# A fused scan and gated feed-forward layer: one product of the gate stage formed for pairs of groups by seven inner products

**Trace summary.** One profiled execution on the slowest core, in us unless ns is written; L12 is line 12 of the kernel. 1 busy time (PEld: TensorE's weight loads), 2 busy tenths in 40 slices (PEclk: granted clock), 3 DMA queues, 4 the chain that ended last, 5 costly groups with the idle time before them and its releaser, 6 DMA issues.

```text
span 2806.7 us, 35279 instructions; the slowest of 8 cores (2797.0 to 2806.7 us)
## 1 busy us (share of the span) xinstructions
PE 2751.8 (98%) x12976; PEld 1254.9 (45%) x12976; DVE 1477.0 (53%) x1619; ACT 696.4 (25%) x810; POOL 176.2 (6%) x285
## 2 busy tenths in 40 slices
PE   4999999999999999999999999999999999999997
PEld 3544444444444444444444444444444444444443
DVE  3332456655555565565555556552215457656765
ACT  3343133333333333333333333320000100000000
POOL 1000000000000000000000000000000001100111
PEclk9999999999999999999999999999999999999999
DMA  8742145568786745554455655459891677666793
GB/s 197 199 160 82 65 94 165 143 154 192 171 163 166 182 131 146 141 148 144 129 159 149 150 137 160 129 189 304 279 313 56 211 219 178 189 244 183 187 242 45
DMA packets 205032, 469.59 MB, mean 167 GB/s; under 512 B 16672, under 2 KB 119360, under 8 KB 178880
## 3 DMA queue, kind: packets, MB, share of 16 engines
q1 hardware_dynamic: 129936, 247.50, 28.1%
q0 software_dynamic: 40464, 138.56, 20.7%
q10 hardware_dynamic: 34464, 81.28, 12.9%
HBM read 280.47 MB, written 165.97 MB: 159 GB/s over the span
## 4 chain that ended last, share of the span: by engine, by line
PE 94%; DMA 3%; DVE 1%; issue 1%; ACT 0%; SPq 0%; POOL 0%; DVEq 0%; ACTq 0%; POOLq 0%
PE ps L373 55%; PE ps L456 22%; PE ps L309 8%; PE ps L404 8%; DMA Wb<-t_scr 1%; DMA xp_scr<-xpr 1%; PE ps L295 1%; DMA xb<-x_full 1%; DMA win<-winT 0%; PE ps L284 0%; DVE Wb L911 0%; DVE stat L677 0%; DVE Wb L925 0%; DVE ot L952 0%; DVE vA L988 0%
## 5 line engine op out<-in xcount | busy, mean ns | idle before, releaser
L456 PE MATMUL ps<-Wb,Fs 128*128 128x512 f16 x3136 | 679.3, 380 | 4.7 <-DVE vA L988 4.1
L456 PEld LDWEIGHTS ps<-Wb,Fs 128*128 128x128 f16 x3136 | 307.0, 98 | 377.0 <-issue 9.1
L373 PE MATMUL ps<-X,wr 128*128 128x512 f16 x2048 | 452.7, 379 | 0.0
L373 PE MATMUL ps<-T,wop 128*128 128x512 f16 x2048 | 452.5, 379 | 0.0
L373 PE MATMUL ps<-X,wop 128*128 128x512 f16 x2048 | 452.5, 379 | 0.0
L373 PEld LDWEIGHTS ps<-X,wop 128*128 128x128 f16 x2048 | 200.4, 98 | 241.6
L373 PEld LDWEIGHTS ps<-X,wr 128*128 128x128 f16 x2048 | 200.2, 98 | 241.8 <-issue 0.7
L373 PEld LDWEIGHTS ps<-T,wop 128*128 128x128 f16 x2048 | 200.3, 98 | 241.6 <-issue 0.2
L309 PE MATMUL ps<-X,win 128*128 128x512 f16 x1024 | 233.8, 382 | 1.3 <-ACT X L485 1.3
L373 PE MATMUL ps<-T,wr 128*128 128x512 f16 x1024 | 231.5, 379 | 0.0
L848 DVE TENSOR_TENSOR sA<-sA,ps 128x1024 f32<-128x1024 f32 x64 | 78.2, 1222 | 280.7 <-PE ps L373 280.7
(11 more groups left out here) (102 smaller groups left out, 2089.7 us busy)
## 6 DMA issues: line engine op xcount, KB each, us to landing
wr<-wgu POOLq DMA_DIRECT2D x64, 1024.0 KB, 9.3
Fs<-f_scr SPq DMA_DIRECT2D x56, 1024.0 KB, 18.7
t_scr<-wt SPq DMA_DIRECT2D x64, 512.0 KB, 6.6
f_scr<-FB SPq DMA_DIRECT2D x64, 512.0 KB, 5.0
Wb<-t_scr SPq DMA_DIRECT2D x32, 1024.0 KB, 14.8
f_scr<-SO SPq DMA_DIRECT2D x48, 512.0 KB, 3.7
Wb<-wd POOLq DMA_DIRECT2D x24, 1024.0 KB, 12.3
y_out<-ot POOLq DMA_DIRECT2D x80, 256.0 KB, 10.3
```

Of the source, the lines that this page charges most:

```text
L373: inst = TE.matmul(bank(2 * pb + h), lhs[:, kt, :], rhs[:, kt, h * 512:(h + 1) * 512], start=bool(first) and kt == 0, stop=(kt == 7), skip ...
L456: inst = TE.matmul(bank(base + t), F[:, kt, t * P:(t + 1) * P], W[:, kt, :], start=fresh and kt == 0, stop=(kt == 15), skip_group_check=no ...
```

**Old kernel.**

| | before |
|---|---|
| time, median of 3 runs (lowest to highest) | 2814.38 us (2814.28 to 2814.78) |
| the profiled execution: time, span of its slowest core | 2808.26 us, 2806.7 us |
| granted TensorE clock, mean of each core | 0.995 to 0.996 of full speed |
| TensorE busy | 2751.8 us, 98% of the span |
| VectorE, ScalarE, GpSimd busy | 1477.0 us (53%), 696.4 us (25%), 176.2 us (6%) |
| VectorE, ScalarE busy from 600 to 1000 us, inside the gate stage | 232.02 us, 134.83 us |
| copy of a pair of banks to sA (128x1024) on ScalarE | 1024 ns, x64 |
| addition of a pair of banks to sA on VectorE | 1222 ns, x64 |
| load of a group's weights, issue to landing | median 9.3 us, shortest 5.0, longest 14.1 |

**Computes.**

```python
xn = layernorm(x)
# branch 1: a decaying scan between two matmuls
xp = einsum('btd,ed->bte', xn, W_in)
dt = softplus(einsum('btd,hd->bth', xp, W_dt) + b_dt)
a  = exp(dt * -exp(log_A))
ys = scan(a, xp)                      # ys[t] = a[t] * ys[t-1] + xp[t]
y1 = einsum('btd,ed->bte', ys, W_out)
# branch 2: int8 weights, 2048 -> 8192 -> 2048
gate = silu(xn @ w_gate * s_gate)
up   = xn @ w_up * s_up
y2   = (gate * up) @ w_down * s_down
out  = x + y1 + y2
```

**Change tried.** Product 1 of an even group and of the odd group behind it are taken together. The four quarters of W21 in the two groups and of X21 form a second 2x2 block product, of seven inner products p1 to p7, each of four matmuls into one bank. The sums of X21 (Ti, and one in place) are formed once, at the end of the front; those of the weights (Si, and two in place) by VectorE in each even group. Six of the inner products run in the even group, between halves of the outer products, and p4 in the odd one. ScalarE copies two interim sums to dN, and VectorE adds the parts to sA. The order of the two Silu activations is turned in even groups. The other six products are as they were.

```diff
+GATE_K = (0, 2, 3, 4, 5, 6)
+EVEN = ((0, 0), (0, 1), "p1", (2, 0), "p2", (2, 1), (3, 0), (3, 1), (4, 0), "p6", (4, 1), "p7",
+        (5, 0), "p5", (5, 1), (6, 0), "p3", (6, 1))
+ODD = ((0, 0), (0, 1), "p4", (2, 0), (2, 1), (3, 0), (3, 1), (4, 0), (4, 1), (5, 0), (5, 1), (6, 0),
+       (6, 1))
+P_NO = {"p1": 1, "p2": 2, "p6": 3, "p7": 4, "p5": 5, "p3": 6, "p4": 7}
+
+
+def m_no(g, k, h=1):
+    return 12 * g + 2 * GATE_K.index(k) + h + 1
...
+    def pe_half(g, k, h):
+        A = 0 if g % 2 == 0 else 3
+        w = wr[g % 2]
+        pb, lhs, rhs, first = {0: (A, w[:, 0], X11, True), 2: (A, wop[:, 1], T2, False),
+                               3: (A, wop[:, 0], T1, False), 4: (2, wop[:, 2], T3, True),
+                               5: (A, wop[:, 3], X22, False), 6: (2, w[:, 3], T4, False)}[k]
+        if k == 0 and h == 0:
+            TE.wait_ge(s_wr[g % 2], 16 * (g // 2 + 1))
+            if g == 0:
+                TE.wait_ge(s_xpe, 78)
+            elif g == 1:
+                TE.wait_ge(s_spz, 5)
+            else:
+                TE.wait_ge(s_g, 2 * (g - 2) + 2)
+        elif k == 2 and h == 0:
+            TE.wait_ge(s_ws, 4 * g + 2)
+            TE.wait_ge(s_cp, 4 * g + 1)
+            if g == 0:
+                TE.wait_ge(s_xs, 4)
+        elif k == 3:
+            TE.wait_ge(s_cp, 4 * g + 2 + h)
+        elif k == 4 and h == 0:
+            TE.wait_ge(s_ws, 4 * g + 3)
+            if g:
+                TE.wait_ge(s_c, 2 * (g - 1) + 2)
+            else:
+                TE.wait_ge(s_xs, 8)
+        elif k == 5 and h == 0:
+            TE.wait_ge(s_ws, 4 * g + 4)
+            TE.wait_ge(s_cp, 4 * g + 4)
+        elif k == 6 and h == 0:
+            TE.wait_ge(s_c, 2 * g + 1)
+        for kt in range(8):
+            inst = TE.matmul(bank(2 * pb + h), lhs[:, kt, :], rhs[:, kt, h * 512:(h + 1) * 512],
+                             start=first and kt == 0, stop=(kt == 7), skip_group_check=not first)
+        inst.then_inc(s_m, 1)
+
+    def pe_inner(i, p):
+        b, lhs, rhs, first = {
+            "p1": (2, wr[0][:, 1, 0:4], X21[:, 0:4, 0:512], True),
+            "p2": (3, wr[0][:, 1, 4:8], X21[:, 4:8, 0:512], True),
+            "p6": (2, Si[:, 0], Ti[:, 1], False),
+            "p7": (3, Si[:, 1], X21[:, 0:4, 512:1024], True),
+            "p5": (2, wr[0][:, 1, 0:4], Ti[:, 0], False),
+            "p3": (2, wr[0][:, 1, 4:8], X21[:, 4:8, 512:1024], False),
+            "p4": (3, wr[1][:, 1, 4:8], Ti[:, 2], False)}[p]
+        if p == "p1":
+            if i:
+                TE.wait_ge(s_i, 5 * (i - 1) + 4)
+            else:
+                TE.wait_ge(s_xpe, 79)
+        elif p == "p2":
+            if i:
+                TE.wait_ge(s_i, 5 * (i - 1) + 5)
+            else:
+                TE.wait_ge(s_xpe, 80)
+        elif p == "p6":
+            TE.wait_ge(s_i, 5 * i + 1)
+            TE.wait_ge(s_S, 4 * i + 2)
+            if i == 0:
+                TE.wait_ge(s_Ti, 3)
+        elif p == "p7":
+            TE.wait_ge(s_i, 5 * i + 2)
+        elif p == "p5":
+            TE.wait_ge(s_dn, 2 * i + 1)
+            TE.wait_ge(s_S, 4 * i + 3)
+        elif p == "p3":
+            TE.wait_ge(s_dn, 2 * i + 2)
+            TE.wait_ge(s_S, 4 * i + 4)
+        else:
+            TE.wait_ge(s_i, 5 * i + 3)
+            if i == 0:
+                TE.wait_ge(s_Ti, 4)
+        for kt in range(4):
+            inst = TE.matmul(bank(b), lhs[:, kt, :], rhs[:, kt, :], start=first and kt == 0,
+                             stop=(kt == 3), skip_group_check=not first)
+        inst.then_inc(s_p, 1)
...
     def pe_gate():
         for g in range(NG):
-            A = 0 if g % 2 == 0 else 3
-            w = wr[g % 2]
-            prods = ((A, w[:, 0], X11, 1), (1, w[:, 1], X21, 1), (A, wop[:, 1], T2, 0),
-                     (A, wop[:, 0], T1, 0), (2, wop[:, 2], T3, 1), (A, wop[:, 3], X22, 0),
-                     (2, w[:, 3], T4, 0))
...
+            for step in (EVEN if g % 2 == 0 else ODD):
+                if step in P_NO:
+                    pe_inner(g // 2, step)
+                else:
+                    pe_half(g, step[0], step[1])
...
+            if g % 2 == 0:
+                i = g // 2
+                if i == 0:
+                    for j in range(6):
+                        AC.wait_ge(s_xst[j], 16 * len(range(j, NU, 6)))
+                else:
+                    AC.wait_ge(s_ca, g)
+                AC.wait_ge(s_p, 7 * i + P_NO["p6"])
+                AC.activation(out=dN[:, 0:512], in_=bank(2), func=AF.Copy).then_inc(s_dn, 1)
+                AC.wait_ge(s_p, 7 * i + P_NO["p5"])
+                AC.activation(out=dN[:, 512:1024], in_=bank(2), func=AF.Copy).then_inc(s_dn, 1)
+                act_g2(g)
+                act_sA(g)
+            else:
+                act_sA(g)
+                act_g2(g)
...
+    def act_sA(g):
+        AC.wait_ge(s_ca, g + 1)
+        AC.activation(out=sA[:, :], in_=sA[:, :], func=AF.Silu,
+                      scale=sg_c[:, g:g + 1]).then_inc(s_g, 1)
+
+    def act_g2(g):
+        AC.wait_ge(s_m, m_no(g, 5))
+        AC.activation(out=g2[:, :], in_=pair(0 if g % 2 == 0 else 3), func=AF.Silu,
+                      scale=sg_c[:, g:g + 1]).then_inc(s_g, 1)
...
+    def dve_Ti123():
+        VE.tensor_sub(out=X21[:, 0:4, 512:1024], in0=X21[:, 4:8, 512:1024],
+                      in1=X21[:, 0:4, 512:1024]).then_inc(s_Ti, 1)
+        VE.wait_ge(s_Ti, 1)
+        VE.tensor_add(out=Ti[:, 1], in0=X21[:, 0:4, 512:1024],
+                      in1=X21[:, 0:4, 0:512]).then_inc(s_Ti, 1)
+        VE.wait_ge(s_Ti, 2)
+        VE.tensor_sub(out=Ti[:, 0], in0=X21[:, 4:8, 512:1024], in1=Ti[:, 1]).then_inc(s_Ti, 1)
+
+    def dve_Ti4():
+        for j in range(6):
+            VE.wait_ge(s_xst[j], 16 * len(range(j, NU, 6)))
+        VE.tensor_sub(out=Ti[:, 2], in0=X21[:, 4:8, 0:512], in1=Ti[:, 1]).then_inc(s_Ti, 1)
+
+    def dve_Si(i):
+        w, v = wr[0], wr[1]
+        VE.wait_ge(s_wr[1], 16 * (i + 1))
+        if i:
+            VE.wait_ge(s_p, 7 * i)
+        else:
+            VE.wait_ge(s_dt, NU)
+        VE.tensor_sub(out=Si[:, 1], in0=w[:, 1, 0:4], in1=v[:, 1, 0:4]).then_inc(s_S, 1)
+        VE.wait_ge(s_S, 4 * i + 1)
+        VE.tensor_sub(out=Si[:, 0], in0=v[:, 1, 4:8], in1=Si[:, 1]).then_inc(s_S, 1)
+        VE.wait_ge(s_S, 4 * i + 2)
+        VE.wait_ge(s_p, 7 * i + P_NO["p2"])
+        VE.tensor_add(out=w[:, 1, 0:4], in0=Si[:, 0], in1=w[:, 1, 0:4]).then_inc(s_S, 1)
+        VE.tensor_sub(out=w[:, 1, 4:8], in0=w[:, 1, 4:8], in1=Si[:, 0]).then_inc(s_S, 1)
...
-            VE.wait_ge(s_m, 14 * g + 4)
+            i = g // 2
             VE.wait_ge(s_cp, 4 * g + 1)
-            VE.tensor_add(out=sA[:, :], in0=sA[:, :], in1=pair(1)).then_inc(s_c, 1)
+            if g % 2 == 0:
+                VE.wait_ge(s_p, 7 * i + P_NO["p1"])
+                VE.tensor_add(out=sA[:, 0:512], in0=sA[:, 0:512], in1=bank(2)).then_inc(s_i, 1)
+                VE.wait_ge(s_i, 5 * i + 1)
+                VE.wait_ge(s_p, 7 * i + P_NO["p2"])
+                VE.tensor_add(out=sA[:, 0:512], in0=sA[:, 0:512], in1=bank(3)).then_inc(s_i, 1)
+                dve_Si(i)
+            else:
+                vchain(VE.tensor_add(out=sA[:, :], in0=sA[:, :], in1=dN[:, :]))
+                VE.wait_ge(s_p, 7 * i + P_NO["p4"])
+                vchain(VE.tensor_add(out=sA[:, 0:512], in0=sA[:, 0:512], in1=bank(3)))
+                VE.engine_nop().then_inc(s_i, 1)
+                VE.engine_nop().then_inc(s_ca, 1)
...
+            if g % 2 == 0:
+                VE.wait_ge(s_dn, 2 * i + 2)
+                VE.wait_ge(s_p, 7 * i + P_NO["p7"])
+                VE.tensor_add(out=dN[:, 512:1024], in0=dN[:, 512:1024], in1=bank(3)).then_inc(s_i, 1)
...
+            if g % 2 == 0:
+                VE.wait_ge(s_p, 7 * i + P_NO["p3"])
+                vchain(VE.tensor_add(out=sA[:, 512:1024], in0=sA[:, 512:1024], in1=bank(2)))
+                VE.engine_nop().then_inc(s_i, 1)
+                VE.engine_nop().then_inc(s_ca, 1)
```

More of the change, by code:

```diff
@@ L163, in build_nc @@
     SO = [at(f"SO{i}", 188416 + 4096 * i, [P, 4, QW], F16) for i in range(2)]
+    Ti = at("Ti", 172032, [P, 3, 4, QW], F16)
+    dN = at("dN", 184320, [P, HT], F32)
+    Si = at("Si", 196608, [P, 2, 4, P], F16)
     xs = at("xs", 198656, [P, SL], F32)
@@ L231, in build_nc @@
     s_fv = sem("s_fv")
+    s_p, s_i, s_S, s_dn, s_ca, s_Ti = (sem(n) for n in ("s_p", "s_i", "s_S", "s_dn", "s_ca", "s_Ti"))
     s_F = [sem(f"s_F{i}") for i in range(4)]
@@ L379, in pe_gate @@
+            for step in (EVEN if g % 2 == 0 else ODD):
[3 more added lines that the diff above has]
+                    pe_half(g, step[0], step[1])
+                if g == 0 and step == (0, 1):
                     pe_dt(NU - 3)
                     pe_dt(NU - 2)
-                if g == 0 and k == 1:
+                if g == 0 and step == "p1":
                     pe_dt(NU - 1)
@@ L394, in pe_wout @@
             elif n == 2:
-                TE.wait_ge(s_c, 3 * 63 + 1)
```

(46 more changed lines are left out.)

**Outcome.** Slower: a run takes 0.82% more time than it did.

| | before | after |
|---|---|---|
| time | 2814.38 us (2813.93 to 2814.81, 5 runs) | 2836.36, 2836.82 and 2841.11 us |
| ratio, 95% interval | | 1.0082 (1.0068 to 1.0097) |
| profiled execution: time, span of its slowest core | 2808.26, 2806.7 us | 2836.82, 2835.3 us |
| TensorE busy; matmuls | 2751.8 us; 12976 | 2737.8 us; 12848 |
| VectorE, ScalarE busy | 1477.0, 696.4 us | 1599.9, 736.1 us |

A forecast was written before the change was run, and what follows sets the result against it. TensorE, never idle in the gate stage, was taken as the bound: 2814.4 - 27.6 (matmuls removed) + 43.5 (copy waits) + 1 (start) = 2831 us, taken as 2830 us, with 2816 to 2842 us 8 times in 10.

The forecast's parts named there:

- The step on the gain: Gate stage, TensorE never idle: 128 matmuls fewer over 32 pairs, each worth 0.2156 us, save 27.6 us.
- The step on the copy: Gate stage: product 2 waits for ScalarE's copy of product 0, 0.62 to 0.83 us, say 0.68, per group; 43.5 us lost.
- the one on the slack: Gate stage: most new sums have microseconds of slack; tightest is p6, 13.8 us into a group, weights landing at about 9.3 us.
- The start: End of the front: inner sums of X21 on VectorE ahead of the last conversions may cost 1 us.

**Why it became slower, and where the prediction stood.**

**The main cause.** In both kernels product 2 adds into the banks that ScalarE copies to sA once product 0 is done. Product 1 used to stand between, 16 matmuls or 3.45 us, and hid the copy. The change puts four matmuls there, 0.86 us. The copy starts 0.31 us after the first of those four and takes 1.02 us, so TensorE stops in 63 of 64 groups, for 0.46 us of idle time, which is 0.62 us of lost slots (a matmul's record reaches 0.16 us past the next slot). 63 x 0.62 = 39.1 us, against a gain of 128 x 0.216 = 27.6 us. It is shown by the run in which the copy alone was made in two halves, with each half of product 2 waiting for its own: the waits went from 63 to between one and five on each of the four cores read, the gate stage from 1572.1 to 1533.2 us (medians of the cores), and the kernel to 2806.7 us, 0.3% faster than before. The same edit on the kernel before left the gate stage at 1548.1 to 1550.3 us (1548.2 to 1548.4 without it). The Trainium skill, "Perfetto Trace Analysis", section "Optimizing Scalar/DVE Operations", has the rule that where ScalarE or VectorE are not saturated and yet leave bubbles on other engines, breaking up their instructions may let work finish sooner; the run agrees, with 38.9 us gained for an activation of 1.02 us turned into two of 0.60 us.

**The step on the gain held.** The prediction took 27.6 us for the 128 matmuls. Where the waits are gone, 1855 matmuls stand in 400 us as before, so each removed one is worth its slot.

**The step on the copy held, its size was a little high.** The prediction expected product 2 to wait for this copy, 0.47 us from the order of the work and 0.21 us for the way from the copy's end to the matmul, 0.68 us in each of 64 groups and 43.5 us in all. The 0.47 us stood; the way took 0.15 us in the trace, as behind a VectorE cast in the front and not 0.36 us as behind the activation there. Measured: 0.62 us in 63 groups, 39.1 us, 4 us less.

**The step that failed is the one on the slack.** The prediction said that most new sums had microseconds of slack. The tightest was p6, an inner product that needs sums of the odd group's weights: it comes 13.8 us into the even group, and the weights land at about 9.3 us. That is the median time of a load whose longest landing before was already 14.1 us, and it left out that the load is issued 0.7 us into the group and that VectorE's two sums take 1.1 us before p6 can start. The trace after has five waits of p6 on the slowest core, 8.1 us. With 4.0 us by which copies to sA come later than the usual 0.46 us (33.0 - 63 x 0.46), and 1.3 us for the addition to sD, they are 13.4 us, or 14.4 us with 0.16 us for the hidden part of six of them. So on that core: 39.1 - 27.6 + 14.4 = 25.9 us of the 26.0 us that the gate stage grew by. Of the 14.4 us, the 8.1 us are read off as late weights. The other waits lie partly behind them, but not all are shown to: with the weights landing earlier, the longest wait for the copy was still 1.7 us on that core, after 2.0 us.

The start, for which the prediction took 1 us, cost the gate stage nothing: its first two groups lost only the one copy wait. It began at 339.1 us on the slowest core, after 339.3 us (median of the cores 339.8 us after 338.4).

The forecast of 2830 us had the sign and the main cause right, and part of its nearness is luck. The two traced executions lie 28.6 us apart, where the sum had 17 us: the copy was 4 us too large, the start 1 us, the late weights and what went with them (14 us) were left out, and so were 3.3 us of the slowest core's down stage and -0.7 us of the rest. That core's waits for VectorE's additions to vA grew there from 4.1 to 7.7 us; why they did was not sought. The ratio of all runs gives only 23 us (2814.38 x 1.0082 = 2837.5 us), as the traced execution of before, 2808.26 us, was 6 us below the median. So the forecast came out 7 us low.

**Why the weights land late.** All the waits for them on the slowest core lie between 690 and 955 us, where GpSimd's queue also converts W_out's weights. With these conversions moved to other groups, in twos, the waits for the weight sums went from 2.5 to 8.1 us a core to 0.8 us at most, and the gate stage from 1572.1 to 1567.1 us. The cost did not vanish: with the halved copy as well, ScalarE waited for the scan's decay factors, up to 8.47 us, and the copy to sD behind them held TensorE. On one core it did so seven times, about 100 us apart, at the pace of the doubled conversions. The Trainium skill, "DMA: Bandwidth & Descriptors", section "Issuing engines are not separate DMA queues", states that transfers started by ScalarE, SyncE and GpSimd run on the same 16 engines and interleave; the trace agrees, as with two conversions in GpSimd's queue a load in ScalarE's came late at their pace, while the transfers were busy 0.98 of the time. Moving p6 1.73 us later gained nothing (2837.3 us): VectorE still stood for the weights, and TensorE waited for the copy to sA (284.5 us over the eight cores, after 257.8) and for the additions and copies to sD instead (38.7 us, after 14.7).

**What stays open.** With the copy in halves the gate stage regained 38.9 us and the kernel only about 30 us. In the run with both the halved copy and the later p6, the cores' spans lay 22.5 us apart (15.6 us in the kernel after, 9.7 us before), and the slowest had the longest gate stage and the longest down stage (688.5 us, 683.7 before). That waits fall unevenly on the cores is seen; why they do is not. Nor was it tried to bring the odd group's weights in earlier, which would take a third buffer.

**What to carry to other kernels.**

Before work is removed from a saturated engine, ask what it was hiding: for each wait, count the slots between the producer's end and the consumer, before and after. Here one product was cut from 16 matmuls to four, and a copy of 1.02 us came out from behind it in every group. A copy in pieces, each waited for by its own piece of the next product, mends it. And where a new consumer moves a transfer's deadline forward, hold the deadline against the longest landing and not the median, and against what waits behind it on an in-order engine.

**What the runs showed of the hardware.**

TensorE's clock fell after some single long waits. In the kernel with the halved copy and the moved conversions, core 7 had a mean granted clock of 0.83 of full speed from 720 to 740 us and from 920 to 940 us, behind waits of 3.86 and 5.55 us. Windows view of that core:

```profile
700.00:720.00 20.00, 18.05 (x84) 8.01 (x82) 8.21 (x9) 6.33 (x9) 0.55 (x1) 1.00 0.94 168
720.00:740.00 20.00, 18.09 (x72) 7.66 (x73) 12.23 (x14) 7.10 (x8) 1.59 (x3) 0.83 0.60 92
900.00:920.00 20.00, 18.91 (x88) 8.38 (x86) 7.59 (x8) 5.82 (x7) 0.55 (x1) 1.00 0.98 168
920.00:940.00 20.00, 15.55 (x63) 6.62 (x64) 12.84 (x15) 8.10 (x9) 1.59 (x3) 0.83 0.54 83
```

Both levels mix in these means, 2.4 GHz and a spell of 1.2 GHz. The 16 matmuls behind the wait of 5.55 us took 5.72 us, and the 16 right ahead of the wait took 3.62 us: the wait cost 2.1 us beyond itself. Behind 0.89 and 1.73 us of waiting the 16 took 3.61 us, behind 2.38 us 5.30 us. The length of the wait alone does not decide it. On core 0 of the same kernel the 16 behind a wait of 3.82 us took 3.61 us. In the kernel after, a wait of 2.54 us on core 0 was followed by 16 matmuls in 5.30 us, and one of 2.53 us on core 7 by four in 1.02 us, at the full rate. The waits of 0.46 us there did nothing of the kind (granted clock 1.00 from 600 to 1000 and from 1400 to 1800 us). Over the span core 7 with the moved conversions had a mean clock of 0.991, cores 0 to 3 had 0.994 to 0.995.
